# Value bias on the transposed attention output, early contexts and a reordered load list in an eight-core attention kernel

**Profile.** The page is one execution under the profiler, slowest core; times in us unless marked ns, Lnnn a source line. Parts: engine busy times, 40 slices in busy tenths (PEclk is TensorE's granted clock), DMA queues, the critical chain, the costliest instruction groups (busy, mean ns, idle before and its releaser), DMA issues. The chain is left out here.

```text
span 485.3 us, 10505 instructions; the slowest of 8 cores (479.3 to 485.3 us)
## 1 busy us (share of the span) xinstructions
PE 437.8 (90%) x4091; PEld 371.5 (77%) x4091; DVE 317.4 (65%) x668; ACT 209.8 (43%) x447; POOL 125.2 (26%) x210
## 2 busy tenths in 40 slices
PE   7877899999999899999999899998998898789884
PEld 7756788889888788888889789886887667566662
DVE  4676477877878657787877877768311446895331
ACT  5421435636356444636636456362523132205440
POOL 7433024323223422224322223220010115111000
PEclk9977599999999879999999999999989975889996
DMA  4368964866856555376485743947320230000000
GB/s 129 78 171 210 181 171 126 214 188 157 208 162 147 173 140 141 111 173 164 121 223 147 192 116 87 223 122 166 102 88 0 79 118 1 1 1 0 1 10 8
DMA packets 47767, 58.81 MB, mean 121 GB/s; under 512 B 8854, under 2 KB 42342, under 8 KB 47718
## 3 DMA queue, kind: packets, MB, share of 16 engines
q1 hardware_dynamic: 46886, 57.51, 46.4%
q10 hardware_dynamic: 832, 0.63, 0.5%
HBM read 30.28 MB, written 0.20 MB: 63 GB/s over the span
## 5 line engine op out<-in xcount | busy, mean ns | idle before, releaser
L676 DVE TENSOR_REDUCE mx<-psum 100x4 f32<-100x1444 f32 (+1 forms) x72 | 106.5, 1488 | 21.0 <-PE psum L884 21.0
L524 ACT ACTIVATE prob<-psum 128x800 f32<-128x800 f32 x96 | 75.5, 843 | 32.2 <-PE psum L905 32.2
L905 PE MATMUL psum<-qstack,kstack 128*128 128x200 f32 x384 | 60.1, 295 | 1.9 <-ACT prob L524 1.4
L905 PEld LDWEIGHTS psum<-qstack,kstack 128*128 128x128 f32 x384 | 52.3, 199 | 6.4 <-ACT prob L524 5.2
L949 PE MATMUL psum<-e 128*128 128x256 f32 x224 | 55.4, 391 | 0.0
L949 PEld LDWEIGHTS psum<-e 128*128 128x128 f32 x224 | 41.4, 194 | 7.0 <-issue 2.2
L836 PE MATMUL psum<-wctx,cparts 128*128 128x256 f32 (+1 forms) x255 | 45.9, 312 | 0.6 <-issue 0.5
L836 PE MATMUL psum<-cparts,wctx 128*128 128x362 f32 x180 | 39.2, 351 | 1.6 <-DVE klo L647 1.6
L836 PEld LDWEIGHTS psum<-wctx,cparts 128*128 128x128 f32 x255 | 36.7, 195 | 2.2 <-issue 1.1
L923 PE MATMUL psum<-prob,v 128*32 128x100 f32 x1536 | 38.2, 258 | 0.0
L923 PEld LDWEIGHTS psum<-prob,v 128*32 128x32 f32 x1536 | 34.6, 114 | 2.5 <-issue 0.7
(11 more groups left out here) (232 smaller groups left out, 729.8 us busy)
## 6 DMA issues: line engine op xcount, KB each, us to landing
kstack<-khi SPq DMA_DIRECT2D x128, 90.5 KB, 3.5
e<-in_w1T SPq DMA_DIRECT2D x16, 512.0 KB, 4.3
e<-in_w SPq DMA_DIRECT2D x16, 512.0 KB, 6.5
qstack<-qhi SPq DMA_DIRECT2D x128, 50.0 KB, 2.0
ctx<-in_ctxT SPq DMA_DIRECT2D x17, 361.0 KB, 3.9
kstack<-klo SPq DMA_DIRECT2D x64, 90.5 KB, 3.2
qstack<-qlo SPq DMA_DIRECT2D x64, 50.0 KB, 2.0
xs<-in_x SPq DMA_DIRECT2D x1, 1200.0 KB
```

What stands on the lines that cost most here:

```text
L524: nc.scalar.activation(prob[:, mc, 8 * h:8 * h + 8, :].rearrange("p (g j) s -> p g (j s)", g=2), psum[:, 2 * h:2 * h + 2, 0:4 * S], ACT.Ex ...
L676: nc.vector.reduce_max(mx[:, 8 * c + 2 * q + a:8 * c + 2 * (q + heads):2], psum[0:S, q:q + heads, 0:M], AX.X).then_inc(quad_free, 1)
L905: last = nc.tensor.matmul(bank(2 * h + q // 2, 4 * S)[:, 2 * S * (q % 2):2 * S * (q % 2) + 2 * S], kstack[:, b % 2, h, q, chunk[mc]], qsta ...
```

**Old kernel.**

| | before |
|---|---|
| time, median of 3 runs | 487.84 us (485.77 to 488.69) |
| the profiled execution's own time | 487.08 us |
| its span on the slowest core (core 3) | 485.3 us |
| spans of all cores | 479.3 to 485.3 us |
| mean granted TensorE clock of core 3 | 0.924 |
| TensorE busy | 437.8 us (90%) |
| VectorE busy | 317.4 us (65%) |
| ScalarE busy | 209.8 us (43%) |
| GpSimd busy | 125.2 us (26%) |

**Computes.**

```python
q = (x @ Wq + bq).reshape(B, N, NUM_HEADS, HEAD_DIM)
k = (y @ Wk + bk).reshape(B, M, NUM_HEADS, HEAD_DIM)
v = (y @ Wv + bv).reshape(B, M, NUM_HEADS, HEAD_DIM)
attn = jax.nn.softmax(jnp.einsum('bnhd,bmhd->bhnm', q, k) * scale, axis=-1)
out = jnp.einsum('bhnm,bmhd->bnhd', attn, v).reshape(B, N, IMAGE_DIM)
h = jax.nn.relu(out @ W1 + b1)
return h @ W2 + b2
...
x = x + jnp.tanh(g_xattn[0]) * _L0_xattn_ref(_layernorm(x), ctx_768, ...)
x = x + jnp.tanh(g_ffn[0]) * _L0_ffn_ref(_layernorm(x), ...)     # normalised over all batches
x = x + jnp.tanh(g_xattn[1]) * _L1_xattn_ref(_layernorm(x), ctx_768, ...)
x = x + jnp.tanh(g_ffn[1]) * _L1_ffn_ref(_layernorm(x), ...)
```

**Change tried.** The bias `bv` is no longer folded into `b1`: ScalarE adds it while it drains the transposed `o`, in two instructions with a bias in place of one without. The products that made the folded bias, VectorE's addition and its semaphores are gone. In the opening, 8 + 4 + 4 + 4 constant products are put around the stacked scores of batch 0. Contexts 1 and 2 are loaded near the start into space of `prob`, which is not yet in use, and context 3 follows context 0 in `ctx`. The other loads are put in another order, and `x` of batches 4 to 15 comes in two pieces. ScalarE drains the transpose of batch 2 earlier and splits context 3 before the first exponentials.

```diff
+        early_ctx = prob[:].rearrange("p m i s -> p (m i s)")[:, 0:4 * MP].rearrange("p (n k m) -> p n k m", n=2, k=2)
+        def context(n, k):
+            return early_ctx[:, n - 1, k, :] if n in (1, 2) else ctx[:, k, :]
...
         def split_hi(act, n, loaded_sem, hi):
-            act.wait_ge(loaded_sem, 16 * n + 16)
+            if n in (1, 2):
+                act.wait_ge(early_loaded[n - 1], 16)
+            else:
+                act.wait_ge(loaded_sem, 16 if n == 0 else 16 * (n - 1))
...
                 load_context_weights(wstage, wstage_loaded[0], Wk0, Wv0)
                 sp.dma_start(xs[:, 1:4, :], x[1:4].rearrange("b s d -> s b d")).then_inc(pair_loaded, 16)
+                for n in range(1, 3):
+                    sp.dma_start(early_ctx[:, n - 1, :, 0:M], ctxT[n].rearrange("(k p) m -> p k m", p=128)).then_inc(early_loaded[n - 1], 16)
...
-                    sp.wait_ge(ctx_lo, b)
-                    sp.wait_ge(ctx_mix, b)
+                    sp.wait_ge(ctx_lo, b if b > 3 else 1)
+                    sp.wait_ge(ctx_mix, b if b > 3 else 1)
...
-                next_context(1)
+                next_context(3)
                 load_query_stacks(0)
-                next_context(2)
+                sp.dma_start(gate[:, 0:2], g_xattn.partition_broadcast(128)).then_inc(loaded, 16)
+                sp.dma_start(gate[:, 2:4], g_ffn.partition_broadcast(128)).then_inc(loaded, 16)
+                sp.dma_start(b2b[:], b2.partition_broadcast(S)).then_inc(loaded, 16)
                 load_key_stacks(0)
                 sp.dma_start(w1s[:], W1.rearrange("(k p) n -> p k n", p=128)).then_inc(mlp_loaded, 16)
                 sp.dma_start(b1s[:], b1).then_inc(mlp_loaded, 16)
                 sp.dma_start(bvs[:], bv0).then_inc(mlp_loaded, 16)
+                load_experts(0)
+                sp.dma_start(w2s[:], W2.rearrange("(k p) n -> p k n", p=128)).then_inc(mlp_loaded, 16)
+                sp.dma_start(xs[:, 4:8, :], x[4:8].rearrange("b s d -> s b d")).then_inc(rest_loaded, 16)
                 sp.dma_start(bqfs[:], bqf).then_inc(mlp_loaded, 16)
-                sp.dma_start(gate[:, 0:2], g_xattn.partition_broadcast(128)).then_inc(loaded, 16)
-                sp.dma_start(gate[:, 2:4], g_ffn.partition_broadcast(128)).then_inc(loaded, 16)
-                sp.dma_start(b2b[:], b2.partition_broadcast(S)).then_inc(loaded, 16)
-                next_context(3)
-                sp.dma_start(w2s[:], W2.rearrange("(k p) n -> p k n", p=128)).then_inc(mlp_loaded, 16)
-                sp.dma_start(xs[:, 4:B, :], x[4:B].rearrange("b s d -> s b d")).then_inc(rest_loaded, 16)
-                load_experts(0)
                 load_key_stacks(1)
                 load_query_stacks(1)
...
+                sp.dma_start(xs[:, 8:B, :], x[8:B].rearrange("b s d -> s b d")).then_inc(last_loaded, 16)
                 for b in range(B):
...
@@ scalar: opening @@
-                    if b >= 1:
+                    if b == 1:
                         drain_xT(b)
...
                     drain_values(b, 2)
+                    if b == 1:
+                        drain_xT(2)
                     if b < 2:
                         split_next(b + 1)
...
+                act.wait_ge(ctx_lo, 3)
+                act.wait_ge(ctx_mix, 3)
+                split_next(3)
                 exponentials(0, 0)
                 exponentials(0, 1)
-                split_next(3)
                 exponentials(0, 2)
...
@@ scalar: steps @@
-                        drain_tail("oT", t, oT[:, 0:2, :], bank(7, 2, S))
+                        if t == 0:
+                            act.wait_ge(mlp_loaded, NMLP)
+                        act.wait_ge(tail_full, tail("oT", t) + 1)
+                        for k in range(2):
+                            last = nc.scalar.activation(oT[:, k, :], bank(7, 2, S)[:, k, :], ACT.Identity, bias=bvs[:, k:k + 1])
+                        last.then_inc(tail_free, 1)
...
@@ vector @@
-                dve.wait_ge(mlp_loaded, NMLP)
-                dve.wait_ge(b1_full, 1)
-                nc.vector.tensor_tensor(b1s[:], b1s[:], bank(7, 4), ALU.add).then_inc(b1_ready, 1)
...
@@ tensor @@
                 scores(1, 3)
-                pe.wait_ge(mlp_loaded, NMLP)
-                for mo in range(4):
-                    for k in range(2):
-                        last = nc.tensor.matmul(bank(7, 4)[:, mo:mo + 1], w1s[:, k, 128 * mo:128 * mo + 128], bvs[:, k:k + 1],
-                                                start=k == 0, stop=k == 1)
-                last.then_inc(b1_full, 1)
+                keep_warm(8)
                 tscores(0, 0)
                 put_parts(1)
+                keep_warm(4)
                 tscores(0, 1)
+                keep_warm(4)
                 tscores(0, 2)
+                keep_warm(4)
```

**Predicted.** The prediction took TensorE, busy 97.06 of 100 us in steady state, as the limit, so only the opening counted. Savings of 6.4 and 3.2 us there made 9.6 us, giving 478.3, called 478.5 us, range 472 to 483.5.

**After the run.** New time over old: 1.0123, so slower.

| | before | after |
|---|---|---|
| time, median | 488.26 us | 495.99 us |
| ratio of the times, 95% interval | 1 | 1.0123 (1.0070 to 1.0176) |
| span of the slowest core in the profile | 485.3 us | 492.8 us |
| spans of all cores in the profile | 479.3 to 485.3 us | 481.9 to 492.8 us |

The ratio leaves disturbed runs out, while each median is over four runs of which one was disturbed (532.48 us before, 520.63 us after). The change makes the kernel slower by 1.2%, about 6 us of 488.

The account below looks back on a forecast made before the run.

Parts of the forecast that it names:

- The step that failed: Steady state: TensorE, busy 97.06 of 100 us, is the limit, so what the opening loses, the end loses.
- The terms of the sum: Opening, up to the first `oTp` transposes: savings of 6.4 and 3.2 us, together 9.6 us.
- The early drain: Opening, queries of batch 2: contexts loaded early and the transpose drained sooner remove about 2 us of waiting.
- the bias product: Opening, before the stacked scores: 2.66 us waiting for `w2s` and 3.57 us of TensorE work leave the path.
- The kept clock: Opening: warming products keep TensorE's clock up through values, expert and first scores to exponentials, saving 3.2 us.
- The other way: Opening: transfers set it, early contexts delay first weights about 5 us, warming products add 1.4; 494 us, chance of slower 0.03.
- The extra ScalarE instruction: Tail of each step: the added instruction lies off the path; no cost was counted.

**Why the prediction was wrong.**

**Main cause.** The kernel became slower because TensorE reached the first step (from the first transposes of `oTp` to the second) 10.8 us sooner on the mean core, while the context of batch 4 was in use at 80.4 us against 81.0 us before. VectorE has to split that context before a copy that frees TensorE's next bank, so TensorE stood for it, 5.46 us on the slowest core. Its load stood behind the same stacks as before, and behind 0.8 MB of x that the new order had put there. The lead became a wait, and the wait cost the clock for a step. With the load of context 4 alone moved ahead of the experts of batch 1, the changed kernel took 483.9 us, a ratio of 0.9878 to the kernel before instead of 1.0123. The x in front is part of it: with x alone moved away, context 4 was in use 5.4 us sooner and the ratio was 1.0039.

**The step that failed** is the prediction's first: that what the opening loses, the end loses, since the steps are bound by TensorE, so that 9.6 us saved in the opening are saved in the end. It took TensorE's 97.06 us of 100 as the limit of the steps and did not ask how far the loads were ahead of it. They were not ahead: in the kernel before, ScalarE already waited 0.20 to 1.62 us for context 4 on four of eight cores. Two limits stood side by side, and the profile showed one. Two runs show that the opening did not count here: 40 more constant products moved the first transposes back by 8.95 us and left the ratio at 1.0131 (1.0023 to 1.0239), and taking out all 20 moved them back by 2.9 us and left it at 1.0118 (1.0080 to 1.0156).

**The terms of the sum**, 9.6 us in the opening, nearly held in size. The mean core gained 10.8 us, core 3, from whose rows they came, 9.2 us (61.66 to 52.48), the slowest core of each profile 5.7 us (61.66 to 55.94). The early drain and the bias product together were to move the stacked scores forward by 6.4 us; on core 3 they moved by 5.4 us (47.29 to 41.89), since the last maxima before them ended 1.6 us earlier and not 2.5. The kept clock was to save 3.2 us; on core 3 the way from those scores to the transposes shrank from 14.4 to 10.6 us, and taking the constant products out cost 2.9 us in the opening on the mean core, with no loss seen in the time.

**The other way**, 494 us because loads set the opening, came near the time by luck: it named loads as the limit and had the wrong place. It had the early contexts delay the first weights by about 5 us. The first value products started at 13.83 us instead of 13.53 on the mean core, 0.3 us later. It also added 1.4 us for 12 constant products at 0.12 us; but the trace shows two instructions of 0.12 us for each product (8 products are x16), and the change adds 20 products, so that by its own rows it was 4.8 us. The loss came 60 us further on, from a load that was issued only 4.1 us earlier (72.5 us instead of 76.6) while TensorE came 10.8 us earlier.

**What was left out** is the price of a wait. After TensorE's waits in the first step, its granted clock on the slowest core was 0.50 from 90 to 100 us, the lower of its two levels (1.2 GHz), and on the mean core the second step took 25.4 us instead of 20.7. The Trainium skill, "TensorE: Matmul & The Clock Gate" (Part 1: The HAM clock gate), says that a hardware activity monitor sets TensorE's clock by how busy it has been of late, at half the rate when it was idle. The trace agrees: the clock was 0.50 after ten us in which TensorE was busy for 4.13. At the second transposes the mean core was still 1.4 us ahead of the kernel before; after the slow step, at the third, it was 3.3 us behind. The price does not follow the length of the wait: the second step took 26.7 to 27.2 us on five cores and 22.9 to 23.1 on three, and among these three is core 4, whose TensorE had waited 7.99 us for the context's split, against 5.46 us on the slowest core, whose second step took 26.9 us. Of the 5.3 us at the sixteenth transposes the last 2 come from later stretches, where the steps of some cores are longer in either kernel; they were not looked into.

**The extra ScalarE instruction** of each tail was rightly held to lie off the path: ScalarE is busy 213.7 us instead of 209.8, and the undisturbed step takes 20.35 us in both kernels.

**Why moving a load works and speeding up its neighbour does not.** The Trainium skill, "DMA: Bandwidth & Descriptors" (Queues, rings and completion order), says that each DMA engine takes the descriptors of a queue in the order of its ring. The trace agrees: with the 0.8 MB of x in front context 4 was in use 7.9 us after its issue, without it 3.6 us. The same page (Issuing engines are not separate DMA queues) calls the time that a sequencer needs to start a transfer usually small beside the transfer. Here one stack load takes 0.6 us of issue beside 2.0 to 3.3 us from issue to landing (medians), and 24 of them are 14.4 us of each step of 20.35. With context 4 early, and GpSimd's product with a late bias moved two steps later so that its wait was gone as well, the first step was at its full pace (20.5 us), the second waited for the query stacks (26.0 us), and the time was 483.7 us, no better. So the list of loads is the next limit. On the slowest core of that run the last query stack landed 2.0 us after its issue, as most do; what was late was its issue. Two pairs of stack loads on the way there took 3.62 and 2.17 us of issue instead of 1.24, and why was not separated.

**What to carry to other kernels.**

Before an opening is shortened, note for each load of the first steps by how much it is ahead of its use; a lead of the compute engine greater than that turns into a wait, and a wait of TensorE can cost more than itself, by the clock of the step after it (4.7 us on the mean core here). In a list of loads that one engine issues in order, what counts is the place of the load that is needed next: moving one context of 0.37 MB forward was worth 2.5% of the kernel, and moving the load of 0.8 MB of x into the third step, in the kernel that had the lead, cost about 10 us. A wait named after an ordinary instruction is to be followed back through the program order of each engine until a transfer or the first late operand is met.

**What was not expected of the hardware.**

- Nearly 9 us of added TensorE work in the opening (40 more constant products) cost nothing measurable (ratio 1.0131 against 1.0123): the first step, which holds the waits, took 22.0 us on the mean core instead of 30.0.
- With 40 more constant products, ScalarE of core 2 waited 4.3 us for a load and TensorE 2.9 us behind it; the granted clock was 1.00 from 70 to 80 us, 0.86 in the ten us with the wait, and 0.50 from 90 to 100 us. On cores 1 and 3 of that run, where ScalarE waited 0.7 and 0.8 us, the next step took 20.9 and 21.0 us.
- A load of 361 KB took 3.4 us from issue to use with the stacks alone in front of it (core 0, x moved to the third step), 8.7 us with 0.8 MB of x ahead (core 0, as changed), and 10.7 us on core 4 of the run with context 4 and GpSimd's product moved and x loaded in the third step, where x was ahead of it again.
